# Two attention and feed-forward layers on eight cores: constant rows spread by TensorE at the start, and weight checks behind the FFN's last rows

**Trace summary.** One profiled execution on the slowest core, in us unless ns is written; L12 is line 12 of the kernel. 1 busy time (PEld: TensorE's weight loads), 2 busy tenths in 40 slices (PEclk: granted clock), 3 DMA queues, 4 the chain that ended last, 5 costly groups with the idle time before them and its releaser, 6 DMA issues.

```text
span 156.7 us, 2419 instructions; the slowest of 8 cores (152.6 to 156.7 us)
## 1 busy us (share of the span) xinstructions
PE 146.5 (93%) x880; PEld 102.0 (65%) x880; DVE 88.1 (56%) x173; ACT 85.0 (54%) x135; POOL 35.2 (22%) x57
## 2 busy tenths in 40 slices
PE   5788998999999999999999999999999998989991
PEld 5533546685697576666758544388899765578980
DVE  0319658798484629374774212334467775884662
ACT  3130286860823577593939275096778445678420
POOL 2110000003704004040120880095005040730010
PEclk9999999999888999999999999999999999999999
DMA  4999999999999999999999999939982710000002
GB/s 107 260 262 335 335 351 358 337 335 339 341 312 299 353 322 343 351 332 334 330 309 349 244 289 339 343 107 282 268 335 49 186 32 4 0 4 0 4 0 71
DMA packets 8586, 37.42 MB, mean 239 GB/s; under 512 B 1723, under 2 KB 2301, under 8 KB 5117
## 3 DMA queue, kind: packets, MB, share of 16 engines
q1 hardware_dynamic: 6557, 25.84, 52.5%
q0 software_dynamic: 1728, 11.01, 22.1%
q10 hardware_dynamic: 288, 0.39, 0.8%
HBM read 36.98 MB, written 0.26 MB: 238 GB/s over the span
## 4 chain that ended last, share of the span: by engine, by line
PE 61%; DMA 19%; DVE 6%; ACT 4%; SPq 4%; issue 2%; POOL 2%; DVEq 0%
PE psum L1040 17%; PE psum L987 16%; DMA down<-in_down 10%; DMA deep<-in_wq 9%; PE psum L1023 4%; PE psum L1010 4%; SPq L283 3%; PE psum L1031 3%; PE psum L1002 2%; PE psum L1307 2%; PE psum L1171 2%; PE psum L1314 2%; PE psum L1235 1%; PE psum L1255 1%; ACT split_hi L487 1%
## 5 line engine op out<-in xcount | busy, mean ns | idle before, releaser
L349 POOL TENSOR_TENSOR turned<-rope_a,rope_b 128x512 f32<-128x512 f32 x7 | 10.0, 1423 | 66.6 <-DVE rope_b L677 64.1
L690 DVE TENSOR_TENSOR prob<-prob,allowed 128x512 f32<-128x512 f32 x8 | 5.5, 692 | 19.4 <-ACT prob L458 19.4
L1040 PE MATMUL psum<-deep,oT 128*128 128x512 f32 x32 | 15.6, 610 | 0.0
L1040 PE MATMUL psum<-ring,oT 128*128 128x512 f32 x32 | 15.4, 610 | 0.0
L650 DVE TENSOR_TENSOR split_lo<-deep,split_hi 128x1024 fp32r<-128x1024 f32 x10 | 12.3, 1268 | 5.6 <-ACT split_hi L487 5.6
L445 ACT ACTIVATE qT<-psum 128x512 f32<-128x512 f32 x8 | 4.8, 598 | 15.3 <-PE psum L1002 15.3
L987 PE MATMUL psum<-split_hi,xnT_hi 128*128 128x512 f32 x28 | 10.6, 495 | 0.2 <-ACT split_hi L487 0.2
L650 DVE TENSOR_TENSOR split_lo<-ring,split_hi 128x1024 fp32r<-128x1024 f32 x8 | 10.4, 1341 | 0.0
L487 ACT ACTIVATE split_hi<-deep 128x1024 fp32r<-128x1024 f32 x10 | 10.0, 1049 | 0.5 <-DMA deep<-in_wq 0.5
L1023 PEld LDWEIGHTS psum<-v_aug,prob 128*128 128x128 f32 x64 | 8.4, 195 | 2.0 <-DVE prob L690 1.5
L987 PE MATMUL psum<-ring,ctxT 128*128 128x512 f32 x16 | 7.9, 604 | 1.5 <-DMA ring<-in_first 1.5
(11 more groups left out here) (231 smaller groups left out, 326.0 us busy)
## 6 DMA issues: line engine op xcount, KB each, us to landing
deep<-in_wq SPq DMA_DIRECT2D x4, 1024.0 KB, 13.6
ring<-in_wo SPq DMA_DIRECT2D x4, 1024.0 KB, 17.0
deep<-in_wo SPq DMA_DIRECT2D x4, 1024.0 KB, 10.4
ring<-in_wq SPq DMA_DIRECT2D x3, 1024.0 KB, 14.9
gate<-in_gate POOLq DMA_DIRECT2D x3, 1024.0 KB, 11.3
up<-in_up POOLq DMA_DIRECT2D x3, 1024.0 KB, 11.7
down<-in_down POOLq DMA_DIRECT2D x3, 1024.0 KB, 10.2
ring<-in_first SPq DMA_DIRECT2D x4, 512.0 KB, 10.4
```

The lines of the kernel that those rows point to most:

```text
L349: nc.gpsimd.tensor_tensor(turned[:], rope_a[:], rope_b[:], ALU.add).then_inc(rope_add, 1)
L690: nc.vector.tensor_tensor(prob[:, g % 2], prob[:, g % 2], allowed[:].unsqueeze(1).to_broadcast([P, G, S]), ALU.mult).then_inc(p_masked, 1)
L1040: last = nc.tensor.matmul(y_ps, oT[:, g % 2, h, :], w[:, h, :], start=False, stop=(g == NKV - 1 and h == G - 1))
```

**Starting point.**

- timed runs, median (lowest to highest): 160.4 us (156.99 to 176.57)
- the profiled execution, its own time: 158.54 us
- its slowest core's span: 156.7 us (cores 152.6 to 156.7)
- PE, DVE, ACT, POOL busy: 146.5, 88.1, 85.0, 35.2 us
- start, 0 to 25 us: PE busy, DMA share: 21.01 us, 0.91
- attention, 25 to 91 us: PE busy, DMA share: 65.42 of 66 us, 1.01
- FFN, 100 to 119 us: PE busy, DMA share: 19.00 of 19 us, 0.79
- 119 to 121.4, 121.4 to 123.3, 123.3 to 126.5 us: PE busy: 2.40, 1.70, 3.20 us
- 126.5 to 131 us: PE busy: 4.17 of 4.5 us

**Computes.**

```python
x = x + xattn0(layernorm(x), ctx, ctx, mask, Wq, Wk, Wv, Wo)   # 32 query heads, 8 kv heads of 128, rotary, tanh cap, softmax
def ffn0(x, gate_t, up_t, down_t, gate_s, up_s, down_s):       # 512 -> 1792 -> 512, int32 weights, scales
    gate_w, up_w = gate_t.astype(f32) * gate_s[:, None], up_t.astype(f32) * up_s[:, None]
    down_w = down_t.astype(f32) * down_s[:, None]
    return (silu(x @ gate_w.T) * (x @ up_w.T)) @ down_w.T
x = x + ffn0(layernorm(x), ...)
def xattn1(qk, v, masks, Wq, bq, Wk, bk, Wv, bv, Wo, bo):      # patches of 128 columns, 8 heads of 8
    q, k, val = Wq @ qk + bq, Wk @ qk + bk, Wv @ v + bv        # v is the context
    scores = where(masks > 0, q.T @ k / sqrt(8), -1e9)
    return (Wo @ gelu(softmax(scores) @ val) + bo) * masks
x = x + xattn1(layernorm(x), ctx, key_mask, ...)
x = x + layernorm(x) @ W.T + bias + low_rank_update            # 16 experts of rank 16
```

**Modification.** It does four things. (1) Key mask, down scales and value bias are loaded as one row each at the very start; TensorE spreads each by a product with a column of ones, and ScalarE copies them out. The context's rows are no longer loaded: TensorE transposes the transposed context, which is there. (2) The small tables (qk_const, up_s, mask_c, wv1) are loaded early in the queue of the weight tiles. (3) In the FFN's last third VectorE's and ScalarE's checks stand behind the rows of the last chunk, the magnitude check is halved and the other half goes to ScalarE, and the flag's product stands behind the first side of the down product. (4) One product of the merge moves from the FFN's end to the second layer, and `seen` is computed in the attention's first step.

```diff
+        ROWS = [("key_mask", key_mask, D, bank[3]), ("down_s", down_s, D, bank[4]), ("bv1", bv1, E1, bank[1])]
...
+        CHECKS_OF_CHUNK = [[[5], [6], []], [[], [], [7]], [[], [8], [10, (9, 0)]], [[], [], [(9, 1)]]]
...
         # sync queue
+            sp.dma_start(qk_const[:], io["qk_const"]).then_inc(key_in, 16)
             for n in range(len(WHOLE), DEEP + RING):
                 tile(n)
+            sp.dma_start(up_s[:], io["up_s"]).then_inc(up_s_in, 16)
+            sp.dma_start(mask_c[:], io["mask_c"]).then_inc(up_s_in, 16)
+            sp.dma_start(wv1[:], io["wv1_t"]).then_inc(v1_in, 16)
...
-            sp.dma_start(key_mask[:], spread(io["key_mask"], D)).then_inc(key_in, 16)
...
-            sp.dma_start(down_s[:], spread(io["down_s"], D)).then_inc(down_s_in, 16)
-            sp.dma_start(ctx1[:], io["ctx"]).then_inc(v1_in, 16)
-            sp.dma_start(wv1[:], io["wv1_t"]).then_inc(v1_in, 16)
-            sp.dma_start(bv1[:], spread(io["bv1"], E1)).then_inc(v1_in, 16)
...
         # ScalarE, first of all, and then after the rows of x are split
+            for name, home, width, _ in ROWS:
+                act.dma_start(home[0:1, :], io[name].rearrange("(o n) -> o n", o=1)).then_inc(rows_in, 16)
...
+            act.wait_ge(spread_mm, 1)
+            nc.scalar.activation(ctx1[:], bank[5], ACT.Copy).then_inc(spread_out, 1)
+            for n, (_, home, width, row_ps) in enumerate(ROWS):
+                act.wait_ge(spread_mm, n + 2)
+                nc.scalar.activation(home[:], row_ps[:, 0:width], ACT.Copy).then_inc(spread_out, 1)
...
         # ScalarE, FFN
-                    if c < len(CHUNKS) - 1:
-                        for n in behind:
-                            sum_squares(n)
+                    for n in behind:
+                        sum_squares(n)
                 hidden_hi(ffn, len(CHUNKS) - 1)
-                for n in behind:
-                    sum_squares(n)
+                if not ffn.general:
+                    sum_squares(LAST_CHECK)
...
         # VectorE, FFN
                 nc.vector.scalar_tensor_tensor(gated[c % 2][:, 0:w], gate_ps[c % 2][:, 0:w], rstd[:], gate_s[:, c0:c0 + w], ALU.mult, ALU.mult).then_inc(ffn.gate_scaled, 1)
-                if c == LAST and not ffn.general:
-                    magnitude(1)
-                    squared_magnitudes()
...
-                if c == LAST - 1:
-                    seen_keys()
                 hidden_lo(fast, c - 1)
-            magnitude(0)
             hidden_rows(fast, LAST)
-
-            dve.wait_ge(squared, len(LOADS) - 1)
-            dve.wait_ge(largest, 3)
+            hidden_lo(fast, LAST - 1)
+            squared_magnitude()
+            hidden_lo(fast, LAST)
+
+            dve.wait_ge(squared, len(LOADS) + 1)
+            dve.wait_ge(largest, 2)
             nc.vector.tensor_reduce(large_any[:], sums[:], AX.X, ALU.max).then_inc(worst, 1)
             dve.wait_ge(worst, 1)
             nc.vector.tensor_scalar(large[:], large_any[:], LARGE * LARGE, None, ALU.is_ge).then_inc(worst, 1)
-            hidden_lo(fast, LAST - 1)
-            hidden_lo(fast, LAST)
             dve.wait_ge(flag_mm, 1)
...
         # TensorE
             pe.wait_ge(ctx_in, 16)
+            for k in range(KT):
+                last = nc.tensor.transpose(bank[5][:, k * P:(k + 1) * P], ctxT[:, k, :], ident[:])
+            last.then_inc(spread_mm, 1)
             project("k", 0, kv_ps, between=lambda: transpose_rows(s_ps))
+            pe.wait_ge(rows_in, 16 * len(ROWS))
+            for _, home, width, row_ps in ROWS:
+                nc.tensor.matmul(row_ps[:, 0:width], ones[0:1, :], home[0:1, :], start=True, stop=True).then_inc(spread_mm, 1)
...
-                if not ffn.general:
-                    merge(1, [0])
                 turn_hidden(ffn, LAST)
...
-                    flag_of_all()
                     contract_side(LAST - 1, 0, range(KT))
                     contract_side(LAST - 1, 1, range(KT // 2))
                     contract_side(LAST, 0, range(KT // 2)).then_inc(ffn.y2_mm, 1)
+                    flag_of_all()
                     contract_side(LAST - 1, 1, range(KT // 2, KT))
                     contract_side(LAST, 1, range(KT // 2)).then_inc(ffn.y2_mm, 1)
```

More of the change, by code:

```diff
@@ L106, in build @@
         hT = [part[:, 0, 0:2 * W].rearrange("p (c t s) -> p c t s", c=2, s=S) for part in split]
-        squares, sums = sb("squares", [P, KT * W], BF16), sb("sums", [P, 3 * len(CHUNKS) + 1])
+        squares, sums = sb("squares", [P, KT * W], BF16), sb("sums", [P, 3 * len(CHUNKS) + 2])
         large_any, large = sb("large_any", [P, 1]), sb("large", [P, 1])
@@ L174, in build @@
         part_in = [[sem(f"tile{n}_part_in{i}") for i in range(PARTS[n])] for n in range(len(WHOLE))]
-        (early_in, tables_in, ctx_in, small_in, key_in, v1_in, gate_s_in, up_s_in, down_s_in, w1_in, cs_in, lora_a_in, lora_b_in, stored) = [
-            sem(n) for n in "early_in tables_in ctx_in small_in key_in v1_in gate_s_in up_s_in down_s_in w1_in cs_in lora_a_in lora_b_in stored".split()]
+        (early_in, tables_in, ctx_in, small_in, key_in, rows_in, v1_in, gate_s_in, up_s_in, w1_in, lora_a_in, lora_b_in, stored) = [
+            sem(n) for n in "early_in tables_in ctx_in small_in key_in rows_in v1_in gate_s_in up_s_in w1_in lora_a_in lora_b_in stored".split()]
         piece_in = [sem(f"piece_in{n}") for n in range(2)]
@@ L180, in build @@
          rope_mul, rope_add, rope_tr, rope_out, v_out,
-         s_mm, s_tanh, p_exp, p_masked, pv_mm, o_inv_done, o_norm, ot_tr, ot_out, empty_set, x_done,
-         squared, largest, worst, piece_used, flag_mm, flag_set, y2_scaled, v1_mm, v1_zeroed, v1_ones, v1_out, g1_preset, seen_set, x_left, x_centre_done, wqk_scaled, x_biased, xT_mm, xT_full, xT_hi, xT_lo, k1_mm, q1_mm, q1_out, k1_full, s1_mm, top_done, top_zeroed, row_set, tops_tr, tops_out, s2_mm,
+         s_mm, s_tanh, p_exp, p_masked, pv_mm, o_inv_done, o_norm, ot_tr, ot_out, rows_set, x_done,
+         squared, largest, worst, piece_used, flag_mm, flag_set, y2_scaled, v1_mm, v1_zeroed, v1_ones, v1_out, g1_preset, spread_mm, spread_out, x_left, x_centre_done, wqk_scaled, x_biased, xT_mm, xT_full, xT_hi, xT_lo, k1_mm, q1_mm, q1_out, k1_full, s1_mm, top_done, top_zeroed, row_set, tops_tr, tops_out, s2_mm,
          p1_out, o1_mm, o1_out, o1_tr, sums_inv, o1_done, gelu_done, g1_masked, g1_hi, g1_lo, gelu_tr, gelu_out, mean_mm, mean_out, y1_mm, y1_full, h1_mm, h1_out, corner_mm, corner_out, corner_in, w_set, lora_set, merge_mm, merge_out, w_full, w_hi_done, w_lo_done, z_mm, z_base, z_done) = [
@@ L186, in build @@
                 "rope_mul rope_add rope_tr rope_out v_out "
-                "s_mm s_tanh p_exp p_masked pv_mm o_inv_done o_norm ot_tr ot_out empty_set x_done "
-                "squared largest worst piece_used flag_mm flag_set y2_scaled v1_mm v1_zeroed v1_ones v1_out g1_preset seen_set x_left x_centre_done wqk_scaled x_biased xT_mm xT_full xT_hi xT_lo k1_mm q1_mm q1_out k1_full s1_mm top_done top_zeroed row_set tops_tr tops_out s2_mm "
+                "s_mm s_tanh p_exp p_masked pv_mm o_inv_done o_norm ot_tr ot_out rows_set x_done "
+                "squared largest worst piece_used flag_mm flag_set y2_scaled v1_mm v1_zeroed v1_ones v1_out g1_preset spread_mm spread_out x_left x_centre_done wqk_scaled x_biased xT_mm xT_full xT_hi xT_lo k1_mm q1_mm q1_out k1_full s1_mm top_done top_zeroed row_set tops_tr tops_out s2_mm "
                 "p1_out o1_mm o1_out o1_tr sums_inv o1_done gelu_done g1_masked g1_hi g1_lo gelu_tr gelu_out mean_mm mean_out y1_mm y1_full h1_mm h1_out corner_mm corner_out corner_in w_set lora_set merge_mm merge_out w_full w_hi_done w_lo_done z_mm z_base z_done").split()]
@@ L210, in build @@
         CHECKS_OF_STEP = [0, 0, 1, 1, 1, 1, 1, 0]
-        CHECKS_OF_CHUNK = [[[5], [6], []], [[], [], [7]], [[], [8], [10, 9]], [[], [], []]]
+        CHECKS_OF_CHUNK = [[[5], [6], []], [[], [], [7]], [[], [8], [10, (9, 0)]], [[], [], [(9, 1)]]]
+        LAST_CHECK = (len(LOADS) - 1, 1)
+        SPLIT_CHECKS, COLUMN = [9, len(LOADS) - 1], {(9, 0): 9, (9, 1): 3 * len(CHUNKS) + 1, (len(LOADS) - 1, 1): len(LOADS)}
         LAST_CHUNK = len(CHUNKS) - 1
@@ L296, in _ @@
                     sp.wait_ge(tile_used, AT["v", 1] + 1)
-                    sp.dma_start(cs[:], io["lora_cs"]).then_inc(cs_in, 16)
+                    sp.dma_start(cs[:], io["lora_cs"]).then_inc(lora_b_in, 16)
                     for t in range(RT):
@@ L301, in _ @@
                         sp.dma_start(lora_a[t], io["lora_a"][t]).then_inc(lora_a_in, 16)
-            sp.dma_start(qk_const[:], io["qk_const"]).then_inc(key_in, 16)
-            sp.dma_start(mask_c[:], io["mask_c"]).then_inc(key_in, 16)
-            sp.dma_start(key_mask[:], spread(io["key_mask"], D)).then_inc(key_in, 16)
             sp.wait_ge(tile_used, AT["q", NKV - 2] + 1)
             sp.dma_start(gate_s[:, 0:FF], spread(io["gate_s"], FF)).then_inc(gate_s_in, 16)
```

(63 more changed lines are left out.)

**Predicted.** TensorE was taken to bound the attention stage; 1.0 us at the start plus 0.9 at the FFN's end, about 2 us on 158.5, led to a forecast of 160.0 us, range 157.0 to 163.5.

**Effect.** The edit cost 14.4% of the run time.

The changed kernel took 179.12 us in the median of four executions (178.21 to 179.41), the kernel before 158.69 us beside it. A fifth took 179.95 us. The ratio is 1.1437, with a 95% interval of 1.1388 to 1.1487. In all five executions two to six of the eight cores ran at a mean granted clock near 0.83; the kernel before has such executions too (176.57 us, one of the four beside it, is the time that they take), and the ratio compares the changed kernel in that condition with the kernel before outside it.

A forecast was written before the change was run, and what follows sets the result against it.

The forecast's parts named there:

- the time that the sum started from: The whole kernel before the change, taken as 158.5 us, to which about 2 us were added.
- The loss at the start: Before the q projection: three one-row products, about 1.9 us, delay it, putting 1.0 us on the path that stays.
- ScalarE's split of the next weight tile: At the start: begun at 20.44 before, it would wait for q's turned rows until about 21.5.
- The four transposes: At the start on TensorE: they fit into a gap before the first projection.
- The FFN's end: At the FFN's end: the lead of the earlier rows is lost and 0.9 us more is added.
- the last transposes: At the FFN's end: they can go at about 121.4 instead of 122.66, 1.3 us earlier.
- the flag's copy: At the FFN's end: it comes near 125.3 instead of 124.33, behind the later checks.
- the addition to the residual: At the FFN's end, following the scaling, which was put at about 126.8 instead of 125.88, 0.9 us more.
- VectorE's last check: At the FFN's end: a check of 1.21 us now stands ahead of the last two tiles' low parts.
- The loads that the change saves and moves: At the FFN's end: the transfers saved, some 0.8 MB, were not what anything there waited for.
- The forecast's sum: Whole kernel: 1.0 at the start plus 0.9 at the FFN's end, about 2 us on 158.5, slightly slower.

**Why the prediction was wrong.**

The forecast was 160.0 us (157.0 to 163.5), from 1.0 us lost at the start, where three products of one row stand ahead of the q projection, and 0.9 at the FFN's end, where the weight checks and their flag come later. (On 158.5 us these two give 160.4; no reason stands for the 160.0.) The measured time is 179.12 us.

**The cause of the 179 us is TensorE's clock on part of the cores.** In all five executions of that series two to six cores ran near 0.83 in the mean: in the trace cores 0 and 1 stepped to 0.81 between 12 and 14 us, kept it until about 170 us and took 176.4 and 175.3 us, while cores 2, 3, 5 and 7 did the same work in 154.6 to 155.3. In a later series the same kernel had such cores in 2 of 12 executions and took 158.72 us in the median; the kernel before had them in 9 of 23 beside it, and in 6 of 13 and 2 of 17 on two other chips. The step that failed was the time that the sum started from, 158.5 us, and the range around it: both took TensorE's clock as full and put its fall at nothing, without a reason, though one of the three times given for the kernel before, 176.57 us, and a stretch of 0.81 from 38 to 52 us in its own profile already showed it. Such a fall costs some 21 us and not 2. Why it struck five of five executions in one series, against one of four of the kernel before beside it, stays open. That the changed start makes it certain by leaving TensorE without a pause is refuted by the 2 of 12; and a pause of 1.5 us put back before the q projection still left two cores near 0.82 in two of four executions.

**The loss at the start was 0.8 us and not 1.0 on undisturbed cores, with the mechanism as forecast.** The forecast let three products of one row (two wide and one narrow, 1.9 us) push back the q projection and with it ScalarE's split of the next weight tile, from where the delay stays. The products took 2.08 us (11.22 to 13.30 on core 3), 0.86 us for the second wide one as priced, and the split then followed q's rows and no longer its tile. The delay was smaller because TensorE had waited at this place for the first q tile before, 0.90 to 1.84 us on six cores, where the forecast's one core showed 0.55: the q projection came 1.2 us later, the split 0.67, the attention's end 0.8. The four transposes cost nothing that shows, as forecast: without them the kernel took 158.3 to 158.96 us, with them 158.08 to 159.06.

What was missing here too is the clock, at its lower level of 1.2 GHz: cores 4 and 6 of the profile were at 0.50 between 14 and 17 us, right after these products, their q projection took 5.40 us instead of 3.70, and they took 156.1 and 156.0 us against 154.6 to 155.3. In the ten executions of the later series without cores at 0.83 the slowest core had a mean clock of 0.982 to 0.989 each time; cores below 0.995 took 156.2 us in the median and the others 155.1. So the slowest core paid some 1 us beyond the 0.8. That this level is the whole of it is not shown: without the transposes the slowest core took 156.8 us in an execution in which every core stood at 1.000, because it started late.

**The FFN's end came out as forecast, a little smaller.** The forecast was that the last transposes gain and that the flag, which every engine loads and branches on before the output is scaled, loses more. Counted from the attention's end on undisturbed cores, the last transposes went 0.86 us earlier (1.3 forecast), the flag's copy came 0.74 us later (1.0), the branch behind it took 1.45 us as before, and the addition to the residual came 0.69 us later (0.9). VectorE's last check of 1.20 us stood ahead of the last low parts, as forecast, and TensorE waited 0.54 us for them. With the old FFN end put back alone, the median core span fell from 155.8 to 155.1 us. The rows that were to gain were not what the end waited for; the flag was.

**The loads that the change saves and moves were put at nothing.** The forecast said that nothing at the FFN's end waited for them; for the FFN's start it had no term. On the core that it was read from, VectorE's first FFN scaling waited 1.74 us for TensorE. On other cores and in other executions that scaling waits for the 7 KB table of the up scales, behind the broadcast gate scales in the queue: 2.26 us on core 5 of the profile before (from its timeline),

```profile
102.71 0.75 DVE L771 SCALAR_TENSOR_TENSOR qT<-psum,rstd,gate_s 128x512 f32<-128x512 f32 x1 [2.26 <-DMA up_s<-in_up_s]
```

and 7.03 and 8.17 us in traces of two kernels with the old loads, where TensorE ran dry, dropped to the lower clock level and the core ended 3.7 us or more behind the others. With that one load moved early and nothing else, the kernel before took 156.5 us in the median (155.72 to 157.37, executions with all clocks above 0.9) against 158.8 beside it, so the late table is worth 2.3 us there. The changed kernel has no late table either: none of its executions with all clocks above 0.9 exceeded 159.06 us, while those of the kernel before went to 163.11. Which of its loads does this is not shown, for with the table's load put back to its old place in the changed kernel four such executions took 158.18 to 159.85 us and no core of the traced one waited for it. What the change gains by this it pays back: 0.8 us and the half-clock stretches at the start, 0.7 us at the flag. The forecast's sum of about +2 us fits the changed kernel's 158.7 us against the 156.5 of the kernel before with the table early (two series on different chips), and not against the kernel before as it stands (158.8 and 159.7 in the median of two series).

**What to carry to other kernels.**

A kernel's time is the slowest of its cores: read the wait that decides on every core, and treat a spread of single cores by several us as a finding, since a small table queued behind a large broadcast can be late on one or two cores in eight and cost nothing on the one that the page shows. When a time moves by more than any sum of rows allows, compare cores of one execution by clock before looking for a cause in the code, and repeat the kernel elsewhere. Moving a check behind the work it guards gains nothing while the end waits for the flag that the check feeds.

**What the runs showed of the hardware.**

- The clock step to 0.81 took neighbouring cores together: 0 and 1 in the profile, and 2 and 3, 4 and 5 or 6 and 7 in other executions, in most of them with the other pair of the same die near 1.0, in some with it (cores 0 to 3 in an execution of 176.69 us with the old FFN end). In the changed kernel's trace it cost 21 us of 155; in the kernel before it appeared once for only some 15 us.
- The lower level, 1.2 GHz, came after two things: TensorE idle for 2.28 us in the FFN (clock 0.57 over the next 4 us), and, on two of eight cores in each of the two traces of the changed kernel, the one-row products at the start, where TensorE was busy all the time (2.00 of 2 us on core 4 between 12 and 14 us) and still stood at 0.50 between 14 and 17. The stretches of core 4 in the changed kernel:

```profile
12.00:14.00 2.00, 2.00 (x6) 0.86 (x5) 1.97 (x5) 1.30 (x3) 0.00 (x0) 0.90 1.02 328
14.00:17.00 3.00, 3.00 (x5) 1.32 (x4) 0.41 (x1) 0.00 (x0) 0.00 (x0) 0.50 1.03 341
17.00:25.00 8.00, 8.00 (x30) 4.41 (x29) 5.62 (x10) 4.25 (x7) 0.00 (x0) 1.00 1.00 340
```

  In the kernel before no core of the traced execution fell to it between 12 and 25 us. What in these products brings it about was not tried.
- The 7 KB table landed 22.1 to 29.1 us after its issue on the cores of the kernel before, and 32.4 and 34.7 us after it on the cores that waited 7.03 and 8.17 us; issued among the early tiles, in the changed kernel or in the kernel before with this load moved, it took 11.0 to 15.9.
